# Expert stage: slot contents found by one-hot products, rows gathered per block, weighted outputs added by DMA

**Profiler page.** One profiled execution on the slowest core, in us unless ns is written; L12 is line 12 of the kernel. 1 busy time (PEld: TensorE's weight loads), 2 busy tenths in 40 slices (PEclk: granted clock), 3 DMA queues, 4 the chain that ended last, 5 costly groups with the idle time before them and its releaser, 6 DMA issues. The chain is left out here.

```text
span 2714.5 us, 32005 instructions
## 1 busy us (share of the span) xinstructions
PE 2218.4 (82%) x8079; PEld 1148.7 (42%) x8080; DVE 1450.7 (53%) x2391; ACT 1066.3 (39%) x3031; POOL 604.2 (22%) x630
## 2 busy tenths in 40 slices
PE   2877788989997999999888989997899817888870
PEld 0332244544443444444444544443555414444430
DVE  3499866767486476766756767486333310111116
ACT  1454235444373444445535444363433402222210
POOL 0144322323122132331222323122001040000006
PEclk8798899999898999998999999898999958999995
DMA  7344321333321223443221333320100057211127
GB/s 282 107 145 155 129 71 55 124 117 136 129 101 41 71 93 110 140 142 109 78 73 56 123 117 138 127 101 36 43 32 32 18 222 249 86 54 54 54 69 221
DMA packets 109714, 287.77 MB, mean 106 GB/s; under 512 B 14160, under 2 KB 15696, under 8 KB 107360
## 3 DMA queue, kind: packets, MB, share of 16 engines
q1 hardware_dynamic: 104416, 269.00, 28.4%
q0 software_dynamic: 5120, 16.78, 1.9%
HBM read 242.87 MB, written 42.88 MB: 105 GB/s over the span
## 5 line engine op out<-in xcount | busy, mean ns | idle before, releaser
L1438 POOL TENSOR_TENSOR hc<-st,bcr 128x512 f32<-128x512 f32 x256 | 360.8, 1409 | 1088.9 <-DVE st L1147 933.9
L1147 DVE TENSOR_TENSOR_SCAN st<-dA,dBu 128x512 f32<-128x512 f32 x256 | 342.8, 1339 | 31.7 <-ACT dA L836 1.3
L492 PE MATMUL ps<-hc,ident 128*128 128x512 f32 x512 | 293.7, 667 | 63.3 <-POOL hc L1438 38.9
L454 PE MATMUL ps<-wring,xT 128*128 128x512 f32 x768 | 344.1, 598 | 1.6 <-ACT xT L920 1.6
L454 PE MATMUL ps<-wring,attnT 128*128 128x512 f32 x640 | 280.9, 594 | 11.6 <-DVE attnT L1173 6.3
L1782 DVE TENSOR_TENSOR hmid<-gact,ps 128x352 f32<-128x352 f32 x39 | 20.3, 521 | 378.2 <-ACT gact L1710 319.4
L454 PEld LDWEIGHTS ps<-wring,xT 128*128 128x128 f32 x768 | 144.5, 191 | 181.9 <-issue 179.8
L674 PE MATMUL ps<-kv,qT 128*128 128x512 f32 (+3 forms) x512 | 186.2, 483 | 38.2 <-ACT prob L969 36.6
L836 ACT ACTIVATE dA<-dtv,a_neg 128x512 f32<-128x512 f32 x256 | 184.8, 726 | 64.5 <-DVE st L1147 64.5
L449 PE MATMUL ps<-ident,prob 128*128 128x128 f32 x1280 | 198.6, 284 | 13.8 <-ACT prob L969 7.1
L1142 DVE TENSOR_TENSOR dBu<-du,bcr 128x512 f32<-128x512 f32 x256 | 203.4, 794 | 8.5 <-DVE qrot L1272 2.3
(11 more groups left out here) (186 smaller groups left out, 3020.2 us busy)
## 6 DMA issues: line engine op xcount, KB each, us to landing
bcr<-bc_scratch SPq DMA_DIRECT2D x256, 512.0 KB, 3.6
wring<-in_qw SPq DMA_DIRECT2D x16, 1024.0 KB, 5.1
wring<-in_ow SPq DMA_DIRECT2D x16, 1024.0 KB, 6.2
wgu<-in_wgu SPq DMA_DIRECT2D x8, 1408.0 KB, 7.0
slot_scratch<-x SPq DMA_DIRECT2D x1, 9984.0 KB, 32.1
xin<-slot_scratch SPq DMA_DIRECT2D x39, 256.0 KB, 2.7
y_scratch<-yo SPq DMA_DIRECT2D x39, 256.0 KB, 2.0
wring<-in_kvw SPq DMA_DIRECT2D x8, 1024.0 KB, 8.5
```

The lines of the kernel that those rows point to most:

```text
L454: last = mm(dst, lhs(k), rhs(k), start=(k == 0), stop=(k == n - 1))
L492: ya_ps.by(mm(ps[:, 7, :], ident[:], hc[:, i % RING, :], start=(n == 0), stop=(n == NS - 1)))
L1147: scan_ok.by(nc.vector.tensor_tensor_scan(st[:, i % RING, :], dA[:, i % AHEAD, :], dBu[:, i % 2, :], 0.0, ALU.mult, ALU.add))
L1438: hc_ok.by(tt(hc[:, i % RING, :], st[:, i % RING, :], bcr[:, i % RING, 1, :], ALU.mult))
```

**Starting point.**

| what | value |
| --- | --- |
| time, median of 3 runs | 2713.73 us (2709.68 to 2719.19) |
| the profiled execution's time | 2716.32 us |
| its span | 2714.5 us |
| PE busy | 2218.4 us (82%) |
| DVE busy | 1450.7 us (53%) |
| ACT busy | 1066.3 us (39%) |
| POOL busy | 604.2 us (22%) |
| software_dynamic DMA queue | 16.78 MB, 1.9% of 16 engines' span |
| DMA rate in the last of the 40 slices of the span | 221 GB/s |
| `slot_scratch<-x`, one issue at the start | 9984 KB, 32.1 us to landing |

**Reference program.**

```python
x = _layernorm(x + attention(x))            # B=4, T=512, D=512
x = _layernorm(x + scan_block(ctx, x))
hidden = x + second_attention(x)        # tok = rmsnorm(hidden)
probs = softmax(tok @ gate_w.T)              # E = 8 experts
topv, topi = top_k(probs, 2)
topw = topv / (sum(topv) + 1e-09)
eo = einsum('eti,edi->etd', silu(tok @ wg.T) * (tok @ wu.T), wd)   # I = 352
moe_out = sum over the two chosen experts of topw * eo
out = _layernorm(hidden + moe_out)
```

**Patch.** The scatter to `slot_scratch`, the store to `y_scratch` and the fetch from it are taken out. From the slot of each pair VectorE makes one-hot tables (`at_place`: place in the block, `at_block`: which block); their product on TensorE gives each slot the number of its token, a second product the weight of its token (in three bf16 parts). Each block then gathers its 128 token rows by an indirect DMA, three blocks ahead; ScalarE scales the output by the weight while it leaves PSUM; an indirect DMA adds the rows to `hid_scratch`, one after the other. Empty slots use a spare tile of rows. The gate and up products are separate steps, and the turns of block j stand between the gate and the up product of block j+1. The loops over blocks are unrolled. The last stage reads the residual in two-tile loads that are all issued at once, and normalises. The zeroing of `slot_scratch` at the start is gone.

```diff
-            sp.wait_ge(zero_ok, 1)
-            sp.dma_start(slot_dram.rearrange("(n p) d -> p n d", p=P), wide(x1[:, 0:1, :], 1, BLOCKS)).then_inc(zero_ok, 16)
...
-            sp.wait_ge(scattered, 16 * 2 * NTT)
-            load(0, 0)
-            load(1, 1)
+            sp.wait_ge(gathered[0], 16)
             weights(1)
-            for pair in range(E // 2 - 1):
-                for s in range(2):
-                    next_load(pair * 2 + s + 2, s)
-                    weights(pair * 2 + s + 2)
-                    store(pair * 2 + s, s)
-            with sp.Fori(E // 2 - 1, PAIRS) as pair:
-                for s in range(2):
-                    next_load(pair * 2 + s + 2, s)
-                    store(pair * 2 + s, s)
-            next_load(LAST, LAST % 2)
-            for j in range(2 * PAIRS, BLOCKS):
-                store(j, j % 2)
-            for t in range(NTT):
-                if t >= 4:
-                    sp.wait_ge(out_stored[t % 4], 16 * (t // 4))
-                sp.dma_start(hid[:, t % 4], hid_dram[t // NT, :, t % NT]).then_inc(hid_in[t % 4], 16)
-                if t >= 2:
-                    sp.wait_ge(ln_ok, t - 1)
-                    sp.dma_start(out[(t - 2) // NT, ((t - 2) % NT) * P:((t - 2) % NT + 1) * P, :], hid[:, (t - 2) % 4]).then_inc(out_stored[(t - 2) % 4], 16)
-            for t in range(NTT - 2, NTT):
-                sp.wait_ge(ln_ok, t + 1)
-                sp.dma_start(out[t // NT, (t % NT) * P:(t % NT + 1) * P, :], hid[:, t % 4]).then_inc(out_stored[t % 4], 16)
-            for stored in out_stored:
-                sp.wait_ge(stored, 16 * (NTT // 4))
+            for e in range(2, E):
+                sp.wait_ge(tk_ps, e - 1)
+                weights(e)
+            sp.wait_ge(added, 16 * BLOCKS)
+            for t in range(0, NTT, 2):
+                sp.dma_start(hid[:, t:t + 2], hid_dram[1 + t:3 + t].rearrange("t p d -> p t d")).then_inc(hid_in[t // 2], 16)
+            for t in range(0, NTT, 2):
+                sp.wait_ge(ln_ok, t + 2)
+                r, t0 = t // NT, t % NT
+                sp.dma_start(out[r, t0 * P:(t0 + 2) * P, :].rearrange("(t p) d -> p t d", p=P), hid[:, t:t + 2]).then_inc(out_stored, 16)
+            sp.wait_ge(out_stored, 16 * (NTT // 2))
...
+            def tabled(bank, c0, c1):
+                for j in range(2):
+                    for t in range(NTT):
+                        last = mm(ps[:, bank, c0 * BLOCKS:c1 * BLOCKS], at_place[:, j, t, :],
+                                  values[:, j, t, c0:c1, :].rearrange("p c b -> p (c b)"),
+                                  start=(j == 0 and t == 0), stop=(j == 1 and t == NTT - 1))
+                        if (c0, t % (NTT // 2)) == (0, NTT // 2 - 1) and (j, t) != (1, NTT - 1):
+                            pe.wait_ge(place_ok, 2 * j + t // (NTT // 2) + 2)
+                return last
+
+            pe.wait_ge(value_ok, 1)
+            pe.wait_ge(place_ok, 1)
+            tabled(6, 0, 2).then_inc(index_ps, 1)
...
+            turn_tokens(0)
+            gates(0)
+            ups(0)
+            pe.wait_ge(part_ok, 1)
+            pe.wait_ge(index_ok, 1)
+            tabled(7, 2, PARTS).then_inc(gate_ps, 1)
+            turn_tokens(1)
+            for j in range(BLOCKS):
+                if j + 1 < BLOCKS:
+                    gates(j + 1)
+                if j == 0:
+                    pe.wait_ge(gate_ok, 1)
+                turn_mid(j)
+                if j + 1 < BLOCKS:
+                    ups(j + 1)
+                if j + 2 < BLOCKS:
+                    turn_tokens(j + 2)
+                down(j)
...
+            def y_out(j):
+                if j == 0:
+                    act.wait_ge(gate_ok, 1)
+                act.wait_ge(yo_ps, j + 1)
+                at_least(act, added, 16 * (j - 1))
+                go(yo[:, j % 2, :], ps[:, 7, :], ACT.Copy, scale=gate_of[:, j:j + 1]).then_inc(yo_ok, 1)
...
+            tokens_out(0)
+            gate(0)
+            tokens_out(1)
+            for j in range(BLOCKS):
+                if j + 1 < BLOCKS:
+                    gate(j + 1)
+                if j + 2 < BLOCKS:
+                    tokens_out(j + 2)
+                y_out(j)
...
-            nc.vector.tensor_copy(place_u[:], place[:]).then_inc(place_ok, 1)
+
+            step(ts(block_no[:], place[:], 1.0 / P, 0.5 / P - 0.5, ALU.mult, ALU.add))
+            step(ts(block_no[:], block_no[:], ROUND, None, ALU.add))
+            step(ts(block_no[:], block_no[:], ROUND, None, ALU.subtract))
+            step(stt(pos_bf[:], block_no[:], -float(P), place[:], ALU.mult, ALU.add))
+            step(tt(at_block[:], over(block_no[:], BLOCKS), wide(wide(blocks[:].rearrange("p (o u b) -> p o u b", o=1, u=1), 1, 2), 2, NTT), ALU.is_equal))
+            tt(values[:, :, :, 0, :], at_block[:], over(tile_no[:], BLOCKS), ALU.mult)
+            ts(values[:, :, :, 1, :], at_block[:], place_no[:, 0:1], None, ALU.mult).then_inc(value_ok, 1)
+            for j in range(2):
+                for t in range(0, NTT, NTT // 2):
+                    some = slice(t, t + NTT // 2)
+                    tt(at_place[:, j, some, :], wide(pos_bf[:, j, some].rearrange("p (t o) -> p t o", o=1), 2, P),
+                       wide(iota_bf[:].rearrange("p (o q) -> p o q", o=1), 1, NTT // 2), ALU.is_equal).then_inc(place_ok, 1)
...
+            tile_of, place_of = (ps[:, 6, c * BLOCKS:(c + 1) * BLOCKS] for c in range(2))
+            v.wait_ge(index_ps, 1)
+            step(ts(index[:], tile_of, 0.0, place_no[:, 0:1], ALU.is_equal, ALU.mult))
+            step(tt(index[:], index[:], place_of, ALU.add))
+            step(tt(index[:], index[:], tile_of, ALU.add))
+            nc.vector.tensor_copy(index_u[:], index[:]).then_inc(index_ok, 1)
+
+            weight = route[:, :, 2 * E:].rearrange("p t j -> p j t")
+            step(nc.vector.tensor_copy(part[:, 0], weight))
+            step(tt(rest[:], weight, part[:, 0], ALU.subtract))
+            step(nc.vector.tensor_copy(part[:, 1], rest[:]))
+            step(tt(rest[:], rest[:], part[:, 1], ALU.subtract))
+            step(nc.vector.tensor_copy(part[:, 2], rest[:]))
+            for c in range(3):
+                last = tt(values[:, :, :, 2 + c, :], at_block[:], over(part[:, c], BLOCKS), ALU.mult)
+            last.then_inc(part_ok, 1)
...
+            def normed(r):
+                v.wait_ge(rstd3, r + 1)
+                for t in range(r * NT, (r + 1) * NT):
+                    ts(hid[:, t], hid[:, t], mv[:, t, 0:1], rstd[:, t:t + 1], ALU.subtract, ALU.mult).then_inc(ln_ok, 1)
+
+            for r in range(B):
+                for t in range(r * NT, (r + 1) * NT):
+                    if t % 2 == 0:
+                        v.wait_ge(hid_in[t // 2], 16)
+                    step(nc.vector.bn_stats(stat[:, t, :], hid[:, t]))
+                    last = nc.vector.bn_aggr(mv[:, t, :], stat[:, t, :])
+                last.then_inc(mv3, 1)
+                if r:
+                    normed(r - 1)
+            normed(B - 1)
...
-            pool.wait_ge(tokens_in, 16)
-            pool.wait_ge(place_ok, 1)
-            for t in range(NTT):
-                for j in range(2):
-                    nc.gpsimd.indirect_dma_start(slot_dram, bass.IndirectOffsetOnAxis(place_u[:, j, t:t + 1], 0),
-                                                 tok[:, t, :], None).then_inc(scattered, 16)
...
+            def gather(j):
+                at_least(pool, tk_ps, j - XIN + 1)
+                nc.gpsimd.indirect_dma_start(xin[:, j % XIN], None, tok_rows,
+                                             bass.IndirectOffsetOnAxis(index_u[:, j:j + 1], 0)).then_inc(gathered[j % XIN], 16)
+
+            def add_rows(j):
+                pool.wait_ge(yo_ok, j + 1)
+                at_least(pool, added, 16 * j)
+                nc.gpsimd.indirect_dma_start(hid_rows, bass.IndirectOffsetOnAxis(index_u[:, j:j + 1], 0),
+                                             yo[:, j % 2], None, compute_op=ALU.add).then_inc(added, 16)
+
+            pool.wait_ge(index_ok, 1)
+            for j in range(XIN):
+                gather(j)
+            for j in range(BLOCKS):
+                if j + XIN < BLOCKS:
+                    gather(j + XIN)
+                add_rows(j)
...
```

More of the change, by code:

```diff
@@ L410, in program @@
                             slot(i)
-            for s in (stored, *moe.values()):
-                sp.sem_inc(s, 1)
+            sp.sem_inc(stored, 1)
             for dst, src in CONST:
@@ L434, in _ @@
                              wide(bc_dram[0, i % NS:i % NS + 1, :], 0, P)).then_inc(bc_in[i % RING], 16)
-            sp.wait_ge(zero_ok, 17)
+            for dram in (tok_dram, hid_dram):
+                sp.dma_start(dram[0], a["x"][0, 0:P, :]).then_inc(spare_ok, 16)
             sp.dma_start(x1[:], a["x"][0].rearrange("(t p) d -> p t d", p=P)).then_inc(x_in, 16)
@@ L1517, in build, with experts @@
         row_sems.close()
[L1519 to L1531, removed]
```

(203 more changed lines are left out.)

91 lines of the change are left out of this document (25 added, 66 removed).

**Forecast.** The prediction placed the change in the expert stage, which sets the end, with PE bounding its block loop. Savings 33 + 31 + 4 - 3.5 + 32 + 4 = 100 us gave 2613 us, range 2585 to 2645.

**Outcome.** Run time went down by 5.7%.

The changed kernel took 2559.22 us (median of 4 runs, 2558.54 to 2563.44) against 2713.15 us before in the same series (2709.68 to 2719.19): a ratio of 0.9434, 95% interval 0.9414 to 0.9454. That is 154 us less; 100 us less were predicted, and the fast end of the range was 2585 us.

What follows compares the result with a forecast made beforehand.

Steps and rivals of the forecast that it cites:

- all four stretches: Span cut at the routing load, first gate product and last eviction's end: predicted -4, -33, -31.5 and -32 us.
- One zero fill less: Start of the kernel: the 9,984 KB zeroing goes, perhaps minus 4 us.
- No scatter ahead of the loop: Before the block loop: 32 scatters and a load give way to tables and one gather, minus 33 us.
- The block loop: PE bounds it; the new order hides waits: minus 1.0 us each for 31 later blocks, predicted -31.5 us over the stretch.
- The early blocks: First eight blocks of the loop: weight loads, one expert per block, leave perhaps minus 4 us.
- The second table product: Extra product on PE, costing about 3.5 us once.
- The last stage: Behind the loop, 78 us: last add, 4.2 MB in and out at 221 GB/s and latencies leave 46, minus 32 us.
- The slower outcome that was named: Serial DRAM adds, one per block: at 13 us instead of some 5 the loop follows, near 2775 us; slower 0.05.

**Why the prediction was wrong.**

The direction was right and all four stretches were named; the size was wrong, 100 us forecast and 154 measured, outside the range. The main cause of the measured outcome is that the expert stage no longer leaves TensorE and the DMAs idle between steps: 137 of the 158 us that left the span came from it, and the largest part, 61 us, from the block loop. Inside the loop the new order of TensorE's work, in which the up product of the next block runs between the turns of the middle product and the down product, is the main thing: with the old order alone put back, the kernel took 2598.4 us in place of 2559.2.

- **One zero fill less, forecast -4 us, measured -19 to -21. This step missed.** The forecast said "perhaps" 4 us and gave no reason; what stood behind the fill in the queue had no term. The trace before shows the load issued 0.55 us behind the fill landing after 35.7 us (9.6 us in the changed kernel), and the weights that must be stored and read back after that. With the fill alone put back the kernel took 2578.2 us in place of 2559.2, and the first attention's first product moved from 46.3 to 60.0 us. The Trainium skill says in "DMA: Bandwidth & Descriptors", section "Queues, rings and completion order", that each DMA engine takes the descriptors of a ring in order; by that rule a 9,984 KB fill delays all that is issued behind it. The trace agrees, with 35.7 against 9.6 us.
- **No scatter ahead of the loop, forecast -33 us, measured -33.4.** Right, and by about the estimated terms: four table operations of 1,024 elements took 4.62 us, one gather's issue 1.22 us, and its rows landed 3.6 us after the issue began (about 3 were estimated).
- **The block loop, forecast -31.5 us, measured -60.9. This step missed most.** The forecast took 1.0 us a block for the new order, from TensorE's idle time in front of the turns of the middle product (0.33 us) and of the down product (0.80 us), and gave no term to the unrolled loops or to the silu that starts on the gate product alone. A block went from 9.77 to 8.08 us, 1.69 less. That the new order hides the wait in front of the down product was right, and it was worth 1.06 us a block. The agreement with 1.0 is in part luck: the 0.33 us were no wait for the middle product, they went when the loops of the old kernel were unrolled, and unrolling brought 0.36 us a block by itself. The silu's earlier start brought another 0.21 us. The early blocks were put at -4 in all: the first six block intervals shrank by 13.4 us (61.8 to 48.4), the 32 behind them by 52.5, where 31 was forecast for 31. The parts of the time from the first to the last block's eviction (368.4 us before, 302.5 after), from runs that do or undo them one after the other:

| what | us |
| --- | --- |
| loops unrolled (the kernel before with this alone: 2702.0 us in place of 2708.9) | 11.7 |
| silu starts after the gate product, no longer after both (taken away from the changed kernel with TensorE's and VectorE's old orders: 2609.0 in place of 2599.4 us) | 8.1 |
| VectorE's order (put back on top of TensorE's: 2599.4 in place of 2598.4 us) | 0.2 |
| TensorE's order (put back alone: 2598.4 in place of 2559.2 us) | 39.1 |
| left, tried by no run alone | 6.8 |

  Of the 6.8 us, the traces show 4.0 in the early blocks: in the unrolled kernel of before TensorE waited that long for the signals that a block's expert weights had landed, and in the changed kernel with the old orders and the late silu it did not wait for them. The shares of silu and of TensorE's order hold for this sequence of runs. In the changed kernel the middle product of the next block is done 4.6 us before its turns begin (2248.02 and 2252.63 us), so there a silu behind both products would, by an estimate from these rows, cost little, and the new order would be credited with nearly all of the 47 us of both; no run tried it.

  TensorE's 1.06 us a block is more than the idle time of 0.80 us in front of the down product. From the start of the turns of the middle product to the next product it took 1.29 us in the old order and 0.32 us in the new, 0.97 less: the printed 0.49 us of the turns holds a tail of 0.17 us that the next product overlaps when it does not wait (its row begins 0.32 us after that of the turns). The other 0.09 us lie between the down product's start and the next gate product's (2.67 and 2.58 us). The second table product was priced at 3.5 us once; it took 1.67 us. Still the first eviction comes 4.9 us later than before, counted from the first gate product (22.3 in place of 17.5 us), for two reasons that had no term: TensorE waited 2.09 us for the turned tokens of block 1, and the eight gate products of that block took 4.16 us at a granted clock of 0.59 (as a share of 2.4 GHz), where the eight up products behind them took 2.37 us at 1.00.
- **The last stage, forecast -32 us, measured -42.3. This step missed in size.** The forecast moved 4.2 MB in and 4.2 MB out at 221 GB/s, the rate of the page's last slice. That slice was the rate of a chain of 256 KB loads, fetches, statistics and stores that wait for each other, not of the DMAs. With eight 512 KB loads issued together, the loads ran at 391 GB/s until the first store. Tile by tile without the fetches, the stage took 50.8 us, near the forecast of 46.
- **The slower outcome that was named** needed 13 us from eviction to landing of an added block. An added block landed 4.8 us after its issue at the median (7.7 at most), so with 8.08 us a block it held the loop nowhere; only the very last two met: the last add was issued 1.9 us after its eviction's end, where 0.3 us is usual, a price of some 1.6 us. "Some 5 us" from eviction to landing was forecast; with 0.3 us from the eviction's end to the issue it was about 5.1.

What stays open: of the 21.2 us by which the expert stage starts earlier, 16.2 are there at the first attention's first product. The other 5 arise later in the rows of the batch, 3 of them in the routing products of the last row: 32 products took 7.00 us at a granted clock of 0.50 (1.2 GHz) before and 3.98 us at 0.92 after. With the fill put back they took 7.00 us at 0.50 again, and in the four traces of other kernels without the fill 3.95 to 4.00 us. So these 3 us come and go with the fill. TensorE did the same in front of them in each: 4.63 us idle, 16 turns, 0.78 us idle. Why the granted clock differs there, 2 ms after the fill, no run here shows.

**What to carry to other kernels.**

Take a block's length as the difference of two starts of the same instruction, and the gain of a new order from what else can run in the gap, from start to start; the idle time in brackets was 1.1 us where 1.7 were to be had. Give each part of a change its own term: here unrolling and the earlier silu had none and brought 0.57 us a block. Before a transfer is called cheap because nobody waits for its data, look at what the same queue issues behind it. A rate taken from a stretch in which loads wait for stores is the rate of that chain, and no bound for a stage that issues its loads together.

**What the runs showed of the hardware.**

- In the changed kernel, an indirect DMA that adds 128 rows of 2 KB to DRAM kept GpSimd for 1.59 us (an indirect gather for 0.99) and landed after 4.8 us; the gather landed after 4.3 us. Adding landed 0.5 us later than moving the same rows the other way.
- With one core running, eight loads from DRAM, 512 KB each and issued together, moved 391 GB/s for 8.3 us, and the zero fill ran at 404 to 413 GB/s for some 25 us. The Trainium skill, in "DMA: Bandwidth & Descriptors", section "Specifications", gives about 358 GB/s as the HBM limit of a core, as half of a stack's 716, and 435 GB/s for the SBUF ports. Both stretches went past the first and stayed below the second; here the measurement decides, for a core whose neighbours ran nothing of this kernel.
- Unrolling the loops of four engines, whose addresses depended on the counter, was worth 0.36 us a block. In "Runtime: NRT & Kernel Launch", section "Instruction fetch mechanics", the Trainium skill says that a taken branch to a target outside the instruction pages at hand must fetch them before it can go on, and gives that as a reason for full unrolling; the gain agrees in direction, but the run does not divide it between the branch and the addresses taken from registers.
